# A graph-attention kernel on one core: the second gram moved into the middle of a projection tile

## The chip, the core and the metric

The kernel runs on one core of one Trainium2 chip. The metric is device time in microseconds (us) of one execution; the program is launched once and computes everything, from inputs in DRAM to the output in DRAM. The engines are named as the profile names them: PE is TensorE's matmuls, PEld its weight loads, DVE is VectorE, ACT is ScalarE, POOL is GpSimd, SP is SyncE, which only issues DMAs here. Each engine runs its own list of instructions in order, and waits on semaphores that the others raise.

## The reference

The input `x` has 16 batch elements of 512 x 512 in float32, and `adj` is a 512 x 512 mask. Cut to what matters:

```python
z_l = x @ W_lang.T;  z_g = x @ W_grav.T;  v = x @ W_V.T
zn  = z_l / max(norm(z_l), EPS)
A_l = max(zn @ zn.T, 0) * not_eye                 # second gram: z_l z_l.T, norms from its diagonal
sq  = sum(z_g * z_g)
A_g = exp(-max(sq + sq.T - 2 * z_g @ z_g.T, 0) / (2 sigma^2)) * not_eye    # first gram: z_g z_g.T
K   = w_l * row_normalised(A_l * adj) + (1 - w_l) * row_normalised(A_g * adj)
out = layernorm(x + (K @ v) @ W_O.T)
```

## The kernel before, in words

The width of a tile is 128 rows (T = 4 tiles of 128 to a side of 512). Every product is made of three TensorE passes (high x high, low x high, high x low), since each operand is kept as a high and a low part. One tile of a projection is thus 4 steps of the contraction with 3 matmuls each, 12 matmuls of 128 x 512, and accumulates in one PSUM bank of a ring of four (`ring`). One row of a gram is 12 matmuls too, of 384 columns (rows 0 and 1) or 256 columns (rows 2 and 3), into one of four other banks (`g_bank`): the missing blocks are mirrored from other rows.

The loop is pipelined over the batch. While batch b is finished, the projections of batch b + 1 are computed. For b = 0 to 13 (`batch`, 14 times) TensorE does, in this order: the first gram of b (`gram_g`), projection tile zg 0 of b + 1, a transposition that spreads the half squares of b along a row (`hsq_as_rows`), zg 1, zg 2, the second gram of b (`gram_l`), zg 3, a transposition that spreads the inverse norms of b along a row (`r_as_rows`), four tiles zl, four tiles u, and four tiles of the output of b (`aggregate`). The last two batch elements run in a hand-ordered list of their own (`last_two`), which calls `gram_l` as a plain step.

Two chains leave TensorE and come back to it around the second gram:

- Ahead of it. The second gram writes the same four banks as the first, so each of its rows waits (`exp_arg`) until DVE has read the first gram's row in `exponent` (L850). For that the mirrored blocks must be in the banks: DVE turns the blocks (`diagonals`, L823 and L830), SP stores them to DRAM (`turn_off`, L282), SP and ACT fetch them back (`fetch_off`, L224), ACT copies them into the banks (`copy_mirrors`, L638), and DVE then computes four exponents. ACT takes the copies behind the high parts of zg 0 and zg 1 (L575), DVE the exponents behind their low parts (L747).
- Behind it. DVE reads the diagonal of each row of the second gram (`diagonals`, L823); after row 3 it clamps the squared norms (`clamp_norms`, L882), POOL raises them to the power -1/2 (L1167), ACT widens the result (`widen_r`, L645), and TensorE transposes it (`r_as_rows`, L473, after a wait on `r_widened`). DVE then spreads the row (L841) and POOL scales the mask with it (L1173).

On ACT, `widen_r` stands behind the exponentials of b and ahead of one scaling of `ag` (L662) and of the high part of zg 3. Matmuls of all products have one of three lines: L333, L334, L335. The mixed matrix K goes through DRAM to be turned, and its low part (`kT_lo`, L941) releases the tiles of the output.

Of the kernel before, what the change touches and what calls it, by code (L numbers as in the profile page):

```python
# [101 lines left out]
def graph_attention(nc, x, adj, w_lang, w_grav, w_v, w_o, gate_logit, log_sigma, out):  # L102
    B, N, D = x.shape
    T = N // P
# [14 lines left out]
    with ExitStack() as ctx:  # L119
# [3 lines left out]
        def sem(name):  # L123
            return ctx.enter_context(nc.semaphore(name))

        def hi_lo(name):
            return sb(name + "_hi", [P, T, D], F32R), sb(name + "_lo", [P, T, D], F32R)

        wgT, wlT, wvo = hi_lo("wgT"), hi_lo("wlT"), hi_lo("wvo")
        xT, zg, zl, kT = hi_lo("xT"), hi_lo("zg"), hi_lo("zl"), hi_lo("kT")  # L130
# [59 lines left out]
        stream_ready, hi_written, evacuated = sem("stream_ready"), sem("hi_written"), sem("evacuated")  # L190
# [128 lines left out]
        def _(pe):  # L319
# [5 lines left out]
            def transposed(bank, blocks):  # L325

                for j, blk in enumerate(blocks):
                    last = nc.tensor.transpose(bank[:, j * P:(j + 1) * P], blk, ident[:, :])  # L328
                return last

            def product_step(psum, left, right, k):
                (lh, ll), (rh, rl) = left(k), right(k)
                nc.tensor.matmul(psum, lh, rh, start=k == 0, stop=False)  # L333
                nc.tensor.matmul(psum, lh, rl, start=False, stop=False)  # L334
                return nc.tensor.matmul(psum, ll, rh, start=False, stop=k == T - 1)  # L335

            def product(psum, left, right):

                for k in range(T):
                    last = product_step(psum, left, right, k)  # L340
                return last

            def column_block(pair, i):
                return lambda k: tuple(t[:, k, i * P:(i + 1) * P] for t in pair)

            def whole_row(pair):
                return lambda k: tuple(t[:, k, :] for t in pair)

            def project(bank, kind, i):

                if kind == "zg":
                    last = product(bank[:, :], column_block(wgT, i), whole_row(xT))
                elif kind == "zl":
                    last = product(bank[:, :], column_block(wlT, i), whole_row(xT))
                else:
                    last = product(bank[:, :], column_block(xT, i), whole_row(wvo))
                last.then_inc(stream_ready, 1)

            def gram_row(z, i, rows_done):

# [51 lines left out]
            for n, (kind, i) in enumerate(PROLOGUE):  # L412
                if kind == "zg":
                    continue
                bank = ring[n % RING]
                claim_bank(n)
                if (kind, i) == ("zl", 0):

                    pe.wait_ge(start_evacuated, len(START))
                elif (kind, i) == ("wvo", 0):  # L420

                    pe.wait_ge(wv_split, T)
                    pe.wait_ge(whole_split, T)
                elif (kind, i) == ("u", 0):

                    pe.wait_ge(evacuated, PROLOGUE.index(("wvo", T - 1)) + 1)
                if kind == "wvo":
                    product(bank[:, :], column_block(wv, i), whole_row(woT)).then_inc(stream_ready, 1)
                else:
                    project(bank, kind, i)  # L430

            class Steps:
# [43 lines left out]
                def project(self, kind, i):  # L476
                    bank = self.begin((kind, 1, i))
                    if (kind, i) == ("zg", 0):
                        pe.wait_ge(whole_split, self.b * T + 2 * T)
                    project(bank, kind, i)  # L480

                def transpose_k(self, db, i):

                    bank = self.begin(("kT", db, i))
                    pe.wait_ge(k_ready, (self.b + db) * T + (i + 1))
                    transposed(bank, [al[:, i, j * P:(j + 1) * P] for j in range(T)]).then_inc(stream_ready, 1)
# [12 lines left out]
            def batch(b, parity, stream):  # L499
                s = Steps(b, stream)  # L500

                s.gram_g(0)
                s.project("zg", 0)
                s.hsq_as_rows(0)
                s.project("zg", 1)
                s.project("zg", 2)
                s.gram_l(0)
                s.project("zg", 3)
                s.r_as_rows(0)
                for i in range(T):  # L510
                    s.project("zl", i)
                for i in range(T):
                    s.project("u", i)
                for i in range(T):
                    s.aggregate(0, i, parity, by_dma=True)

            def last_two(b, stream):
# [37 lines left out]
                for i in range(T):  # L555
                    s.aggregate(1, i, 1)
                    if i + 2 < T:
                        s.transpose_k(1, i + 2)

            all_batches(pe, batch, last_two)  # L560

        @block.scalar
        def _(act):
# [40 lines left out]
            class Steps:  # L604
# [16 lines left out]
                def copy_off(self, db, diag_read, done, row_tiles=range(T)):  # L621

                    for i in row_tiles:
                        mine = [s for s, (a, _) in enumerate(OFF_BLOCKS) if a == i]
                        j0 = OFF_BLOCKS[mine[0]][1]
                        act.wait_ge(diag_read, (self.b + db) * T + (i + 1))
                        nc.scalar.activation(off[:, mine[0]:mine[-1] + 1, :],
                                             g_bank[i][:, j0 * P:(j0 + len(mine)) * P]
                                             .rearrange("p (c n) -> p c n", n=P), ACT.Copy).then_inc(done, 1)

                def copy_mirrors(self, which, done, banks):

                    act.wait_ge(off_loaded, self.b * (32 * QN) + (16 * QN) * (("g", "l").index(which) + 1))
                    mirrored = off_wide.rearrange("p (b s i) -> p s b i", b=QN, i=Q)
                    for j in banks:
                        mine = [s for s, (_, c) in enumerate(OFF_BLOCKS) if c == j]
                        i0 = OFF_BLOCKS[mine[0]][0]
                        nc.scalar.activation(  # L638
                            g_bank[j][:, i0 * P:(i0 + len(mine)) * P].rearrange("p (s b i) -> p s b i", b=QN, i=Q),
                            mirrored[:, mine[0]:mine[-1] + 1, :, :], ACT.Copy).then_inc(done, 1)  # L640
# [102 lines left out]
        def _(dve):  # L743
# [62 lines left out]
            class Steps:  # L806
# [12 lines left out]
                def diagonals(self, db, rows_done, factor, col, done, row_tiles=range(T), turned=None):  # L819

                    for i in row_tiles:
                        dve.wait_ge(rows_done, self.rows(db, i))
                        nc.vector.scalar_tensor_tensor(  # L823
                            out=diag_out[:, i, :], in0=g_bank[i][:, i * P:(i + 1) * P], scalar=factor,
                            in1=ident[:, :], op0=ALU.mult, op1=ALU.mult, accum_out=col[:, i:i + 1])\
                            .then_inc(done, 1)
                        if turned is not None:
                            mine = [s for s, (a, _) in enumerate(OFF_BLOCKS) if a == i]
                            j0 = OFF_BLOCKS[mine[0]][1]
                            nc.vector.transpose(  # L830
                                off_wide.rearrange("p (d s i) -> p s d i", d=QN, i=Q)[:, mine[0]:mine[-1] + 1],
                                g_bank[i][:, j0 * P:(j0 + len(mine)) * P]).then_inc(turned, 1)
# [391 lines left out]
```

## Time and profile before

| | us |
|---|---|
| median of three runs | 969.12 |
| lowest, highest | 967.76, 969.14 |
| the profiled execution, its own time | 971.3 |
| its span, first to last instruction | 969.6 |
| PE busy | 956.4 (99%) |
| DVE busy | 699.6 (72%) |
| ACT busy | 323.6 (33%) |
| POOL busy | 146.3 (15%) |

All rows come from the one profiled execution, and all their times count from the start of its span. A row of a timeline has the start in us, the duration in us, the engine, the line, the operation, the tile written and the tiles read, and the count; at its end, in brackets, the time for which the engine was idle before it and what ended that. Matmuls overlap: a matmul of 512 columns is shown as 0.39 us long, yet the next one starts 0.23 us after it, so the time that TensorE needs is read from the starts.

### The profile page before, as it was taken

The numbers are of one execution on the slowest core, as the hardware profiler recorded it, in microseconds if no ns is written. First come the engines' busy times: TensorE is split into PE (matmuls) and PEld (weight loads), VectorE is DVE, ScalarE is ACT, GpSimd is POOL, SyncE is SP. The second block draws the span as 40 slices with busy tenths as digits, with TensorE's granted clock in tenths as the row PEclk, the third lists the DMA queues.
The fourth block names the chain that finished last, engine by engine and source line by source line (L and its number), as shares of the span: only waits on it lengthen the run. The fifth ranks groups of instructions, "written<-read, shape, count | busy, mean of one in ns | idle before, by whom it ended". The sixth has DMA issues, their size and how long they took to land.

```text
span 969.6 us, 13226 instructions
## 1 busy us (share of the span) xinstructions
PE 956.4 (99%) x4802; PEld 827.4 (85%) x4802; DVE 699.6 (72%) x1954; ACT 323.6 (33%) x632; POOL 146.3 (15%) x155
## 2 busy tenths in 40 slices
PE   9999999999999999999999999999999999999997
PEld 7888888988888888888888889888888988889885
DVE  4567768767785777858677786777858767685588
ACT  5333243232422423243232432423233232432331
POOL 2002120021200212110021200212101121200231
PEclk9999999999999999999999999999999999999999
DMA  8322353442534434353442534434344442533001
GB/s 218 86 61 80 100 144 101 114 154 86 120 109 114 147 101 119 108 141 99 120 143 81 136 105 119 146 98 122 107 114 126 120 131 93 136 98 120 1 23 66
DMA packets 215872, 106.78 MB, mean 110 GB/s; under 512 B 140544, under 2 KB 187648, under 8 KB 215808
## 3 DMA queue, kind: packets, MB, share of 16 engines
q1 hardware_dynamic: 189504, 92.04, 34.1%
q10 hardware_dynamic: 26304, 13.90, 4.9%
q8 instruction: 38, 0.62, 0.3%
q14 instruction: 26, 0.21, 0.1%
HBM read 63.44 MB, written 42.47 MB: 109 GB/s over the span
## 4 chain that ended last, share of the span: by engine, by line
PE 90%; DVE 5%; DMA 3%; issue 1%; ACT 0%; POOL 0%; ACTq 0%; POOLq 0%; SPq 0%; DVEq 0%
PE ring L333 22%; PE ring L334 22%; PE ring L335 22%; PE g_bank L333 8%; PE g_bank L335 8%; PE g_bank L334 8%; DMA off<-off_turned 1%; DMA off_turned<-off 1%; DMA k_turned<-ag 1%; PE g_bank L328 1%; DVE al L928 1%; DVE al L905 0%; DVE bn L966 0%; DVE kT_lo L761 0%; DMA y<-in_x_dram 0%
## 5 line engine op out<-in xcount | busy, mean ns | idle before, releaser
L747 DVE TENSOR_TENSOR zg_lo<-ring,zg_hi 128x512 fp32r<-128x512 f32 x64 | 43.9, 690 | 103.3 <-ACT zg_hi L575 103.2
L1180 POOL TENSOR_TENSOR rstd<-var_eps,neg_half 128x1 f32<-128x1 f32 x64 | 41.5, 650 | 416.7 <-DVE var_eps L974 416.7
L333 PE MATMUL ring<-xT_hi,wgT_hi 128*128 128x512 f32 x256 | 102.0, 398 | 0.0
L333 PE MATMUL ring<-xT_hi,wlT_hi 128*128 128x512 f32 x256 | 101.1, 395 | 0.0
L334 PE MATMUL ring<-xT_lo,wgT_hi 128*128 128x512 f32 x256 | 100.1, 391 | 0.0
L335 PE MATMUL ring<-xT_hi,wgT_lo 128*128 128x512 f32 x256 | 99.8, 390 | 0.0
L334 PE MATMUL ring<-xT_lo,wlT_hi 128*128 128x512 f32 x256 | 99.7, 390 | 0.0
L335 PE MATMUL ring<-xT_hi,wlT_lo 128*128 128x512 f32 x256 | 99.7, 390 | 0.0
L333 PE MATMUL ring<-wvo_hi,xT_hi 128*128 128x512 f32 x256 | 99.7, 389 | 0.0
L335 PE MATMUL ring<-wvo_hi,xT_lo 128*128 128x512 f32 x256 | 99.6, 389 | 0.0
L334 PE MATMUL ring<-wvo_lo,xT_hi 128*128 128x512 f32 x256 | 99.6, 389 | 0.0
L1173 POOL TENSOR_TENSOR mask_r<-mask,row 128x512 f32<-128x512 f32 x63 | 80.2, 1307 | 52.3 <-DVE row L841 52.3
L333 PE MATMUL g_bank<-zl_hi 128*128 128x384 f32 (+1 forms) x256 | 79.3, 310 | 4.2 <-DVE ag L850 4.2
L333 PE MATMUL g_bank<-zg_hi 128*128 128x384 f32 (+1 forms) x256 | 79.2, 309 | 0.0
L335 PE MATMUL g_bank<-zg_hi,zg_lo 128*128 128x384 f32 (+1 forms) x256 | 79.1, 309 | 0.0
L335 PE MATMUL g_bank<-zl_hi,zl_lo 128*128 128x384 f32 (+1 forms) x256 | 79.1, 309 | 0.0
L334 PE MATMUL g_bank<-zl_lo,zl_hi 128*128 128x384 f32 (+1 forms) x256 | 79.0, 309 | 0.0
L334 PE MATMUL g_bank<-zg_lo,zg_hi 128*128 128x384 f32 (+1 forms) x256 | 79.0, 309 | 0.0
L747 DVE TENSOR_TENSOR zl_lo<-ring,zl_hi 128x512 fp32r<-128x512 f32 x64 | 43.5, 681 | 33.5 <-ACT zl_hi L575 33.3
L1167 POOL TENSOR_TENSOR r<-nsq_max,neg_half 128x4 f32<-128x4 f32 x16 | 16.9, 1056 | 328.4 <-DVE nsq_max L882 328.4
L575 ACT ACTIVATE zl_hi<-ring 128x512 fp32r<-128x512 f32 x64 | 37.9, 593 | 80.2 <-PE ring L335 80.2
L575 ACT ACTIVATE zg_hi<-ring 128x512 fp32r<-128x512 f32 x64 | 38.2, 597 | 68.4 <-PE ring L335 66.6
(126 smaller groups left out, 2211.9 us busy)
## 6 DMA issues: line engine op xcount, KB each, us to landing
xb<-in_x_dram SPq DMA_DIRECT2D x60, 256.0 KB, 4.6
out_dram<-y SPq DMA_DIRECT2D x60, 256.0 KB, 2.0
k_turned<-ag SPq DMA_DIRECT2D x56, 256.0 KB, 2.5
y<-in_x_dram SPq DMA_DIRECT2D x14, 1024.0 KB, 7.1
off_turned<-off SPq DMA_DIRECT2D x28, 384.0 KB, 2.3
al<-k_turned SPq DMA_DIRECT2D x112, 64.0 KB, 2.3
al<-k_turned ACTq DMA_DIRECT2D x112, 64.0 KB, 2.6
off<-off_turned SPq DMA_DIRECT2D x56, 96.0 KB, 2.4
```

The lines of the kernel that those rows point to most:

```text
L328: last = nc.tensor.transpose(bank[:, j * P:(j + 1) * P], blk, ident[:, :])
L333: nc.tensor.matmul(psum, lh, rh, start=k == 0, stop=False)
L334: nc.tensor.matmul(psum, lh, rl, start=False, stop=False)
L335: return nc.tensor.matmul(psum, ll, rh, start=False, stop=k == T - 1)
L575: nc.scalar.activation(pair[0][:, i, :], bank[:, :], ACT.Copy).then_inc(hi_written, 1)
L747: nc.vector.tensor_tensor(pair[1][:, i, :], bank[:, :], pair[0][:, i, :].bitcast(F32), ALU.subtract).then_inc(evacuated, 1)
L928: nc.vector.scalar_tensor_tensor(out=al[:, i, :], in0=al[:, i, :], scalar=scale_l[:, i:i + 1], in1=ag[:, i, :], op0=ALU.mult, op1=ALU.add) ...
L1167: nc.gpsimd.tensor_tensor(r[:, :], nsq_max[:, :], neg_half[:, :], ALU.pow).then_inc(r_ready, 1)
L1173: nc.gpsimd.tensor_tensor(mask_r[:, i, :], mask[:, i, :], row[:, :], ALU.mult)\
L1180: nc.gpsimd.tensor_tensor(rstd[:, i:i + 1], var_eps[:, i:i + 1], neg_half[:, 0:1], ALU.pow)\
```

## The change

The four rows of the second gram move from ahead of tile zg 3 into the middle of it, between the second and the third of its four contraction steps. The waits that each gram row has, the bank that the tile claims and the transposition behind the tile stay as they are. The last two batch elements are left alone; the rest of the diff only gathers the operands of a projection into a helper.

```diff
+            def operands(kind, i):
+                if kind == "zg":
+                    return column_block(wgT, i), whole_row(xT)
+                if kind == "zl":
+                    return column_block(wlT, i), whole_row(xT)
+                return column_block(xT, i), whole_row(wvo)
+
             def project(bank, kind, i):
...
+                product(bank[:, :], *operands(kind, i)).then_inc(stream_ready, 1)
...
+                def project_around(self, kind, i, between):
+
+                    bank = self.begin((kind, 1, i))
+                    for k in range(T // 2):
+                        product_step(bank[:, :], *operands(kind, i), k)
+                    between(0)
+                    for k in range(T // 2, T):
+                        last = product_step(bank[:, :], *operands(kind, i), k)
+                    last.then_inc(stream_ready, 1)
...
                 s.project("zg", 2)
-                s.gram_l(0)
-                s.project("zg", 3)
+                s.project_around("zg", 3, s.gram_l)
                 s.r_as_rows(0)
```

## Rows read from the trace of the kernel before

**Rows 1.** The page: an engine's busy us (share of the span) xinstructions.

```profile
PE 956.4 (99%) x4802; PEld 827.4 (85%) x4802; DVE 699.6 (72%) x1954; ACT 323.6 (33%) x632; POOL 146.3 (15%) x155
```

**Rows 2.** Waits: engine, tile, line <- releaser: us in total, times, longest.

```profile
PE g_bank L333 <- DVE ag L850: 4.2, 3, 1.6
```

**Rows 3.** Timeline of PE, second gram and tile zg 3, regular batch at 122 us.

```profile
128.84 0.39 PE L335 MATMUL ring<-xT_hi,wgT_lo 128*128 128x512 f32 x1
129.06 0.33 PE L333 MATMUL g_bank<-zl_hi 128*128 128x384 f32 x1
129.24 0.34 PE L334 MATMUL g_bank<-zl_lo,zl_hi 128*128 128x384 f32 x1
...
136.12 0.40 PE L333 MATMUL ring<-xT_hi,wgT_hi 128*128 128x512 f32 x1
...
137.50 0.39 PE L333 MATMUL ring<-xT_hi,wgT_hi 128*128 128x512 f32 x1
...
138.87 0.27 PE L473 MATMUL ring<-ident,r_wide 128*128 128x128 f32 x1
138.90 0.48 PE L333 MATMUL ring<-xT_hi,wlT_hi 128*128 128x512 f32 x1
```

**Rows 4.** Timelines of DVE, POOL and ACT, same batch, behind the second gram.

```profile
136.32 0.29 DVE L823 SCALAR_TENSOR_TENSOR diag_out<-g_bank,ident 128x128 bf16<-128x128 f32 x1 [0.38 <-PE g_bank L335]
...
136.98 1.01 POOL L1167 TENSOR_TENSOR r<-nsq_max,neg_half 128x4 f32<-128x4 f32 x1 [19.43 <-DVE nsq_max L882]
...
138.02 0.31 ACT L645 ACTIVATE r_wide<-r 128x128 f32<-128x128 f32 x1 [6.32 <-POOL r L1167]
```

**Rows 5.** Timelines of ACT and PE, first and last of the 14 regular batches.

```profile
80.16 0.31 ACT L645 ACTIVATE r_wide<-r 128x128 f32<-128x128 f32 x1 [6.44 <-POOL r L1167]
...
80.89 0.27 PE L473 MATMUL ring<-ident,r_wide 128*128 128x128 f32 x1
...
838.63 0.31 ACT L645 ACTIVATE r_wide<-r 128x128 f32<-128x128 f32 x1 [6.32 <-POOL r L1167]
...
839.48 0.27 PE L473 MATMUL ring<-ident,r_wide 128*128 128x128 f32 x1
```

**Rows 6.** Timelines of ACT and PE near the end: the late transposition of r.

```profile
937.35 0.31 ACT L645 ACTIVATE r_wide<-r 128x128 f32<-128x128 f32 x1 [1.70 <-POOL r L1167]
...
937.72 0.33 PE L473 MATMUL ring<-ident,r_wide 128*128 128x128 f32 x1
937.88 0.82 PE L371 MATMUL g_bank<-ident,off 128*128 128x128 f32 x6
```

**Rows 7.** Timeline of PE: the three late starts of the second gram.

```profile
302.76 0.39 PE L335 MATMUL ring<-xT_hi,wgT_lo 128*128 128x512 f32 x1
304.75 0.44 PE L333 MATMUL g_bank<-zl_hi 128*128 128x384 f32 x1 [1.61 <-DVE ag L850]
305.03 0.34 PE L334 MATMUL g_bank<-zl_lo,zl_hi 128*128 128x384 f32 x1
...
479.89 0.45 PE L333 MATMUL g_bank<-zl_hi 128*128 128x384 f32 x1 [0.97 <-DVE ag L850]
...
713.64 0.45 PE L333 MATMUL g_bank<-zl_hi 128*128 128x384 f32 x1 [1.58 <-DVE ag L850]
```

**Rows 8.** The page, DMA issues: count, KB each, median us from issue to landing.

```profile
off_turned<-off SPq DMA_DIRECT2D x28, 384.0 KB, 2.3
```

**Rows 9.** Timeline of SP's queue: store and fetch of the blocks ahead of 304.75.

```profile
295.48 0.33 SPq L282 DMA_DIRECT2D off_turned<-off  x1
300.33 0.80 SPq L224 DMA_DIRECT2D off<-off_turned  x2
```

**Rows 10.** Windows: stretch, its us, busy us (count) of PE, PEld, DVE, ACT, POOL, clock, DMA share, GB/s.

```profile
298.00:316.00 18.00, 16.39 (x90) 14.42 (x89) 11.12 (x41) 6.58 (x15) 1.01 (x1) 1.00 0.51 104
```

**Rows 11.** Timelines of DVE and PE: first low part of K, first output tile.

```profile
157.61 0.69 DVE L941 TENSOR_TENSOR kT_lo<-al,kT_hi 128x512 fp32r<-128x512 f32 x1
...
160.76 0.39 PE L333 MATMUL ring<-u_odd_hi,kT_hi 128*128 128x512 f32 x1
```

More of the change, by code:

```diff
@@ L347, in whole_row @@
                 return lambda k: tuple(t[:, k, :] for t in pair)
-            def project(bank, kind, i):
[L351 to L357, printed above, removed]
+            def operands(kind, i):
[4 more added lines that the diff above has]
+                return column_block(xT, i), whole_row(wvo)
+            def project(bank, kind, i):
+                product(bank[:, :], *operands(kind, i)).then_inc(stream_ready, 1)
             def gram_row(z, i, rows_done):
```

## The prediction, made before the changed kernel ran

> **What bounds the kernel now.** I read the page's busy shares first: PE is busy for 956.4 us, 99% of the span [rows 1]. So time can only change where TensorE idles or issues other work, and the change issues the same matmuls as before. The list of waits comes next. Its largest sum for PE is 4.2 us in three waits, the longest 1.6, for the exponents ahead of the second gram [rows 2]; the few others lie at the start and the end, where the change does nothing. The transposition of r stands nowhere in that list, so in all 14 regular batches the inverse norms are there when TensorE comes to it. How narrowly, only the timelines tell, and they decide this case: the moved gram is covered by half a tile more ahead of it, and covers the chain behind it by half a tile less.
>
> **Half a tile.** In the batch at 122 us tile zg 3 starts at 136.12, its seventh matmul at 137.50, and the transposition behind it at 138.87 [rows 3]. Its two halves take 1.38 and 1.37 us, 2.75 in all. The gram begins at 129.06 and ends, counted by starts, at 136.12: 7.06 us. Gram and tile share no bank, and the passage from tile to gram shows no gap (128.84 to 129.06 is the tile's pace, 129.06 to 129.24 the gram's), so one more passage costs nothing in itself.
>
> **What it removes: waits ahead of the gram.** Three of 14 batches have one [rows 7]. In the first of them the gram could have started one matmul pitch, 0.23, after the last matmul of zg 2: at 302.99. It started at 304.75, 1.76 late; the row shows 1.61 of it as idle, since a matmul's modelled end lies 0.15 behind its pitch. With the same 0.15 the other two, 0.97 and 1.58 idle, were 1.12 and 1.73 late. After such a wait the second matmul follows at 0.28 instead of 0.18 (304.75 to 305.03; 129.06 to 129.24 in rows 3), so refilling the pipe adds some 0.11 each. The three cost 1.87 + 1.23 + 1.84 = 4.94 us. The first comes from one slow round trip: the blocks' store takes 2.3 us from issue to landing in the median [rows 8], and here the fetch behind it goes out 4.85 us after the store [rows 9], some 2.5 late. With 1.38 us of zg 3 ahead of the gram the lateness falls to 0.38, 0 and 0.35; with the refill 0.49 + 0 + 0.46 = 0.95 stays. Saved: 4.0 us, in this execution. In the other 11 batches nothing is saved, since nothing waits.
>
> **What it adds: a wait behind the gram.** The chain back to TensorE starts at the end of the gram's row 3, and I measure it from 136.12, the start that follows the gram. DVE reads the diagonal at 136.32, having been idle for 0.38 until PE ended; POOL, idle for 19.43 us until DVE has clamped the norms, works from 136.98 for 1.01; ACT, idle for 6.32 us before, widens at 138.02 for 0.31 and ends at 138.33 [rows 4]. Every link was idle before it, so the chain is pure latency: it moves with the gram's end and doesn't shrink because the gram comes later. From the end of ACT to TensorE one late transposition gives the price: ACT ends at 937.66, the transposition starts at 937.72 [rows 6], 0.06. The transposition can thus start 138.39 - 136.12 = 2.27 us after the gram. Before, the whole tile offered 2.75, and 0.48 was to spare. Now the second half offers 1.37 to 1.38, and TensorE stands for 0.89 us, in each batch. ACT starts r_wide 0.85 ahead of the transposition in this batch [rows 3, 4] and in the last regular one [rows 5], and 0.84 or 0.85 in the eleven others of the kind; in the first batch it is 0.73 [rows 5], so that one has 0.12 less to spare and waits 1.01. The sum is 13 x 0.89 + 1.01 = 12.6 us.
>
> Queued behind the waiting transposition, in order on the same engine, are all of zl, u and the output tiles. Nothing overtakes it, and as TensorE is the bound, no slack elsewhere gives the time back.
>
> The refill after each new wait is a thing the trace of before doesn't show in just this place. From below it costs nothing; from above, the late transposition is followed by the next start at 0.16 (937.88, rows 6) where 0.03 is normal (138.90, rows 3), so 0.13. The refill at the gram, 0.11, lies between, but a transposition is followed by a slow first tile matmul even without a wait, so part is paid already. I take 0.08, 14 x 0.08 = 1.1 us (ends 0 and 1.8).
>
> The Trainium skill ("TensorE: Matmul & The Clock Gate", section "Single matmul latency") gives a lone warm matmul a constant of some 166 ns beside its columns, which back-to-back matmuls hide from one another; paid in full at 14 new waits, that would be 2.3 us, and the loss 14.9 instead of 13.7. The rows above show 0.11 to 0.13 at a wait, so the trace charges less.
>
> **What moves along at no cost.** No DMA moves on a queue. ACT's high part of zg 3 stays behind r_wide and one scaling, which keep their distance from the gram's end; DVE does the low part behind it, ahead of the row of r; all this is as late against the gram as before. What starts from the gram's end and must return to TensorE later (mirrored blocks, masks, K) loses 2.75 - 2.27, some 0.4 us, of its cover. The tightest of these returns I find is K: kT_lo of the first row ends at 158.30 and the first output tile starts at 160.76 [rows 11], 2.46 to spare, so 2.0 is left. That cover costs nothing unless a round trip through DRAM is as slow as that of rows 9 (2.5 over the median): then 0.5 us each. The clock stays: in the stretch with the 1.61 us wait it was granted at 1.00 (2.4 GHz) [rows 10], and the new waits are shorter.
>
> **Sum.** 12.6 + 1.1 - 4.0 = +9.7 us against the profiled execution's own time: 971.3 + 9.7 = 981.0 (span 969.6, 1.7 around it). The median of the runs shown is 2.2 us below that time. If this is a fixed price of profiling, the median goes to 978.8. If instead the other runs had fewer slow round trips (2.2 / 1.65 is 1.3 of the three), less is saved, 1.7 x 1.33 = 2.3 us, and the median goes to 969.1 + 13.7 - 2.3 = 980.5. I take 979.8, between them and nearer the second, since the runs shown differ among themselves by 1.4 us, about the price of one such wait.
>
> **Rivals.**
> - *Not slower: slow round trips are common in unprofiled runs, and the half tile ahead of the gram catches them.* The place is the start of the gram, the price saved is 4.0 / 3 = 1.33 per slow trip, and it decides once more than 13.7 / 1.33, 10 of the 14 batches, have one. With 11, 969.1 + 13.7 - 14.6 = 968.2. For it speaks only that they happen at random; against it, 3 of 14 in the profile, and runs no slower than it. Chance 0.03.
> - *The chain behind the gram hides after all*, because a link starts early once DVE comes to the gram with less queued. Then only the saving stays, 969.1 - 4.0 = 965.1, or about 972 if half of each wait vanishes (6.9 of 13.7 less some 4.0). Against it: DVE waited for PE, 0.38 us, ahead of the last diagonal already, and POOL and ACT were idle [rows 4]. Chance 0.04, half of it below the bound of no change or within it.
> - *More is lost:* the shorter cover of K and of the mirrored blocks turns slow round trips into new waits, 0.5 us each, and the refill costs its upper end. With four such trips: 979.8 + 2.0 + 0.7 = 982.5. For it: three slow trips in one queue's 14; against it: 2.0 us of cover left. Chance 0.10.
> - *The forecast as summed:* 0.83. That the matmuls aren't in the order that the diff says has no chance worth a number: TensorE runs its list in order.
>
> **How the numbers follow.** The wait per batch is known to some 0.05 (0.7 in all), the refill to 0.8, the saving lies between 1.3 and 4.0, and 1.4 separates the runs. Low: 14 x 0.84, no refill, 4.0 saved, 969.1 + 11.8 - 4.0 = 976.9; high: the third rival and the spread of the runs, 983.0. I give 976.5 to 983.0, which leaves the first two rivals and some of the third out. A measurement of this kernel tells a change from none at about 0.2%, 1.9 us. Slower by more than that: forecast, third rival and half the second, 0.95; within it 0.03, faster 0.02, shared by the first two rivals.
>
> **What would show it.** In the changed kernel's waits PE (or its weight load) should stand at the transposition of r, released by ACT's r_wide, in 14 batches with 0.6 to 0.9 us each (the idle time counts from the modelled end of a matmul, some 0.15 after its pitch). From the start behind the gram to the transposition I expect 2.27 us in the timeline, and for an undisturbed batch a period about 0.97 longer than before. The waits ahead of the gram should fall below 1 us in all. POOL's work at 1.01 and ACT's at 0.31 should be unchanged, the clock at 1.00. It is wrong if the transposition follows the half tile without a gap, or if a wait for DVE or DMA shows in zl, u or the output tiles.

## The result, and the profile after

The changed kernel takes 978.48 us (978.43 to 978.75, 4 runs), the kernel before 968.44 (967.72 to 969.14, 4 runs). The ratio is 1.0106, 95% interval 1.0093 to 1.0118: slower by 10.0 us. The forecast was 979.8, the range 976.5 to 983.0. One of the eight runs of a later version, with three quarters of the tile at both places, took 3418.92 us for a reason that no trace shows, and the ratio below is without it.

The lists of waits changed places. For the changed kernel (engine, tile and line, releaser: us in total, times, longest; lines behind the new function are 9 higher than before, and differ by a few in the experiments):

```profile
PE ring L473 <- ACT r_wide L654: 10.1, 14, 0.8
...
PE ring L333 <- DVE kT_lo L756: 1.0, 1, 1.0
```

The three waits for the exponents [rows 2] are gone, and in their stead PE waits for ACT's `r_wide` in each of the 14 regular batches; the wait of 1.0 at the end was there before. The page of the changed kernel gives, line by line, the chain of work that ended last. It holds links of the r chain (the clamped norms raised by POOL, the widening by ACT), where that of the kernel before named the trip of the blocks (`off_turned`, `off`) with 1% each:

```profile
PE ring L333 23%; PE ring L334 23%; PE ring L335 23%; PE g_bank L335 8%; PE g_bank L333 8%; PE g_bank L334 8%; POOL r L1176 1%; PE ring L473 1%; PE g_bank L328 0%; DMA y<-in_x_dram 0%; ACT r_wide L654 0%; DVE diag_out L832 0%; DVE off L839 0%; DVE al L937 0%; PE ring L328 0%
```

The batch that answers to [rows 3, 4], in timelines of PE, then of DVE, POOL and ACT:

```profile
130.09 0.39 PE L335 MATMUL ring<-xT_hi,wgT_lo 128*128 128x512 f32 x1
130.32 0.33 PE L333 MATMUL g_bank<-zl_hi 128*128 128x384 f32 x1
...
137.37 0.40 PE L333 MATMUL ring<-xT_hi,wgT_hi 128*128 128x512 f32 x1
...
138.53 0.39 PE L335 MATMUL ring<-xT_hi,wgT_lo 128*128 128x512 f32 x1
139.64 0.33 PE L473 MATMUL ring<-ident,r_wide 128*128 128x128 f32 x1 [0.72 <-ACT r_wide L654]
139.73 0.47 PE L333 MATMUL ring<-xT_hi,wlT_hi 128*128 128x512 f32 x1
```

```profile
137.58 0.29 DVE L832 SCALAR_TENSOR_TENSOR diag_out<-g_bank,ident 128x128 bf16<-128x128 f32 x1 [0.38 <-PE g_bank L335]
...
138.03 0.13 DVE L891 TENSOR_SCALAR nsq_max<-nsq 128x4 f32<-128x4 f32 x1
138.23 1.01 POOL L1176 TENSOR_TENSOR r<-nsq_max,neg_half 128x4 f32<-128x4 f32 x1 [20.79 <-DVE nsq_max L891]
139.28 0.31 ACT L654 ACTIVATE r_wide<-r 128x128 f32<-128x128 f32 x1 [7.68 <-POOL r L1176]
```

From the start behind the gram (137.37) to the transposition (139.64) it is 2.27 us, the chain as read before the change, link by link. The half tile fills 1.38 of it, TensorE is late by 0.89. The next start follows at 0.09 where it was 0.03 [rows 3], 0.06 of refill (the time until matmuls follow each other at their pace again). ACT's `r_wide` starts at 139.28 in the second batch and at 846.10 in the last regular one, 12 periods apart: 58.90 us each, all within 58.89 to 58.93. Before, these were 138.02 [rows 4] and 838.63 [rows 5]; less the 4.94 that the three late batches cost, that is 57.97 each. So a batch costs 0.93 more.

### The profile page after: what moved, and what is told of

Its sections match the earlier page's. It is cut to its first block, busy times and chain, and to the rows that moved or that the text cites. A ratio compares the mean times of both kernels' runs of the same rounds, so it can differ in the third digit from the quotient of the medians.

```text
span 976.6 us, 13226 instructions
## 1 busy us (share of the span) xinstructions
PE 957.4 (98%) x4802; PEld 825.4 (85%) x4802; DVE 700.2 (72%) x1954; ACT 321.8 (33%) x632; POOL 146.4 (15%) x155
## 4 chain that ended last, share of the span: by engine, by line
PE 94%; DVE 2%; POOL 2%; issue 1%; DMA 0%; ACT 0%; POOLq 0%; SPq 0%; DVEq 0%
PE ring L333 23%; PE ring L334 23%; PE ring L335 23%; PE g_bank L335 8%; PE g_bank L333 8%; PE g_bank L334 8%; POOL r L1176 1%; PE ring L473 1%; PE g_bank L328 0%; DMA y<-in_x_dram 0%; ACT r_wide L654 0%; DVE diag_out L832 0%; DVE off L839 0%; DVE al L937 0%; PE ring L328 0%
## 5 line engine op out<-in xcount | busy, mean ns | idle before, releaser
L832 DVE SCALAR_TENSOR_TENSOR diag_out<-g_bank,ident 128x128 bf16<-128x128 f32 x128 | 36.2, 285 | 42.8 <-PE g_bank L335 42.5
```

The lines of the kernel that those rows point to most:

```text
L832: nc.vector.scalar_tensor_tensor(out=diag_out[:, i, :], in0=g_bank[i][:, i * P:(i + 1) * P], scalar=factor, in1=ident[:, :], op0=ALU.mult, ...
```

## The experiments

Theory: the r chain takes 2.27 us from the gram's end, and what the tile behind the gram doesn't cover, TensorE waits. Rival: a tile left half done and taken up again costs by itself. The first four runs share their runs of the kernel before (median 968.51), the next four theirs (968.75).

**Both moves: the transposition of r between the halves of zl 0.**

```diff
-                s.r_as_rows(0)
-                for i in range(T):
+                s.project_around("zl", 0, s.r_as_rows)
+                for i in range(1, T):
                     s.project("zl", i)
```

> The changed kernel, with the transposition of r moved as well: from ahead of tile zl 0 to between its two halves. Theory (the r chain back to TensorE, 2.27 us, is longer than the half tile behind the gram, 1.38): the transposition now comes 1.38 + 1.38 = 2.76 us after the gram, as late as before the change, so the 14 waits vanish while the gram keeps its half tile ahead. Taking 14 x 0.93 and 0.1 for the first batch from 978.5 gives 965.4 us, about 3 below the kernel before, or up to 2 more if the K chain, whose cover shrinks by 1.38 to some 1.1 us, is now caught by slow DMA round trips. Rival (leaving a tile half done and coming back to it is what costs, 0.93 us per passage of this sort): the waits don't matter, a second split tile adds again, 978.5 + 13 = 991; at the least 978.5.

Measured: 965.64 us (965.15 to 965.97), ratio to before 0.9963, interval 0.9950 to 0.9977. Its list of waits has neither r nor the exponents, only those at the start and the end:

```profile
PE g_bank L378 <- POOL ident L1160: 1.6, 1, 1.6
PE ring L333 <- DVE kT_lo L756: 1.0, 1, 1.0
PE g_bank L328 <- DMA y<-in_x_dram: 0.2, 1, 0.2
```

In its second batch ACT and PE again stand as before the change, 0.85 apart:

```profile
138.65 0.31 ACT L654 ACTIVATE r_wide<-r 128x128 f32<-128x128 f32 x1 [7.68 <-POOL r L1176]
...
139.50 0.27 PE L473 MATMUL ring<-ident,r_wide 128*128 128x128 f32 x1
139.52 0.48 PE L333 MATMUL ring<-xT_hi,wlT_hi 128*128 128x512 f32 x1
```

Two split tiles in a batch, and no loss: the rival falls. This version is faster than both kernels: it takes 0.2 to 0.5% less than the one before.

**The gram after one, or after three, of the four steps of zg 3.**

```diff
-                    for k in range(T // 2):
+                    for k in range(1):          # 3 in the other run
                         product_step(bank[:, :], *operands(kind, i), k)
                     between(0)
-                    for k in range(T // 2, T):
+                    for k in range(1, T):
```

> The changed kernel with the gram after 1 of the 4 steps of zg 3 (0.69 us ahead, 2.07 behind). Theory: the transposition waits 2.27 - 2.07 = 0.20 us, with 0.05 of refill 0.25 per batch, 3.6 us in all over the 965.4 us of a run without any wait, so 969.0; slow round trips ahead of the gram, about two per run, cost 1.2 instead of 1.87 each: 971 us. Rival (the split itself costs): as the changed kernel, 978.5 us.

> The changed kernel with the gram after 3 of the 4 steps of zg 3 (2.07 us ahead, 0.69 behind). Theory: the transposition waits 2.27 - 0.69 = 1.58 us, with 0.05 of refill 1.63 per batch, 22.9 us over 965.4: 988.3 us. Rival (the split itself costs): as the changed kernel, 978.5 us.

Measured: 970.07 us (ratio 1.0017, 1.0008 to 1.0026) and 988.19 us (1.0201, 1.0187 to 1.0215). The periods of undisturbed batches are 58.23 and 59.60, that is 0.26 and 1.63 above 57.97, where 0.25 and 1.63 were expected; with the half, 0.93. The added time thus rises by 0.67 and then by 0.70 for each 0.69 us of cover taken from behind the gram. With a quarter ahead, the list of waits names r only once, with 0.2 in the first batch: the others are late by 0.2, of which idle time shows some 0.15 less. By the starts the chain takes 2.26 us there too (136.82 to 139.08). With three quarters ahead, PE in the second batch:

```profile
140.90 0.39 PE L335 MATMUL ring<-xT_hi,wgT_lo 128*128 128x512 f32 x1
142.70 0.33 PE L473 MATMUL ring<-ident,r_wide 128*128 128x128 f32 x1 [1.41 <-ACT r_wide L654]
```

**The changed order, with the chain starting a row earlier.**

```diff
+                if b:
+                    s.clamp_norms(0, T - 2)      # waits for rows 0 to 2 of the gram
+                    dve.wait_ge(r_clamped, b + 1)
                 s.scale_of_ag(0)
                 s.diagonals(0, gl_rows, 1.0, nsq, gl_diag, [3], turned=gl_off)
-                s.clamp_norms(0)
+                if not b:
+                    s.clamp_norms(0)
```

> The changed kernel's order on TensorE, untouched; on DVE the clamp of the norms goes ahead of the diagonal of the gram's row 3 (in batches 1 to 13), so that the fourth row tile uses the norms of the batch before: that part of the result is not the reference's. The r chain starts 1.44 us sooner (a row of 256 columns) and can be back 0.83 us after the gram, less than the 1.38 of the half tile. Theory: 13 of the 14 waits vanish, 965.4 + 1.0 for the first batch = 966.4 us, up to 2 more if the K chain is caught by slow round trips. Rival (the split itself, or the gram's later place for any other reason than r): the time stays at 978.5 us.

Measured: 969.23 us (966.7 to 970.8). TensorE's list is that of the changed kernel, and 9.3 us are gone, so the waits for r were the loss. It is 0.8 above the upper end of what was expected. In its profiled run, of 969.03 us, the list of waits says why:

```profile
PE ring L333 <- DVE kT_lo L950: 2.0, 2, 1.5
...
PE ring L473 <- ACT r_wide L654: 0.8, 1, 0.8
```

The 0.8 is the first batch, left as it was; the 2.0 are two late returns of K, in the 6th and the 13th batch, which lengthen two periods by 2.6 us: 965.4 + 1.0 + 2.6 = 969.0. K is late because the blocks of the second gram, which K needs, were late on their way through DRAM. The fetch follows the store by 4.52 and 4.32 us in these two batches, where it is 2.33 to 2.35 in the others, and in the 6th the way on from the fetch takes 0.9 longer than in the 5th:

```profile
370.10 0.34 SPq L282 DMA_DIRECT2D off_turned<-off  x1
374.62 0.79 SPq L224 DMA_DIRECT2D off<-off_turned  x2
...
777.77 0.35 SPq L282 DMA_DIRECT2D off_turned<-off  x1
782.09 0.78 SPq L224 DMA_DIRECT2D off<-off_turned  x2
```

With both moves, where K has as little cover, no store of these blocks was late (2.33 to 2.36). Its reserve, from the end of the first `kT_lo` to the first output tile, was 1.37 to 1.46 us in 11 batches (332.57 to 333.95 in the 5th), but 0.21 to 0.80 in the 1st, 6th and 11th. What made the two stores late stays open.

**Only the transposition moved, the gram where it was.**

```diff
                 s.gram_l(0)
                 s.project("zg", 3)
-                s.r_as_rows(0)
+                s.project_around("zl", 0, s.r_as_rows)
```

> The kernel before, with the gram ahead of tile zg 3 where it was, and only the transposition of r moved between the halves of zl 0. Theory (the 2.9 us that the version with both moves is faster than before are the waits ahead of the gram, caught by the half tile there): moving r alone changes nothing, since it waited nowhere: 968.5 us, and PE again waits for the exponents in some batches; undisturbed batches keep their period of 57.97 us. Rival (the gain came from r's later place, or from the second split): 965.6 us.

Measured: 967.75 us (966.0 to 969.7), ratio 0.9988, 0.9978 to 0.9999. Three batches wait for the exponents again, and the rest keep 57.97:

```profile
PE g_bank L333 <- DVE ag L860: 2.5, 3, 1.1
```

So the gain of both moves, 2.9 us, is for the larger part the half tile ahead of the gram. Some 1 us is left for r's move alone, by an interval that ends just short of no change. That 1 us can't lie in the undisturbed batches, whose period is unchanged. In the profiled run the three late batches were less late (1.1 idle at most, where [rows 7] have 1.61), and the fetch followed the late stores by 4.43 and 4.45 us, for 4.85 before; whether r's move has a part in that is open.

**A quarter, and three quarters, at both places.**

> The gram after 1 of the 4 steps of zg 3, and the transposition of r after 1 of the 4 steps of zl 0. The chain has 2.07 + 0.69 = 2.76 us again, so no wait for r in either theory of the gain. If the gain is the catching of slow round trips, a quarter catches less of each: a late start of 1.76 falls to 1.07 and with the refill costs 1.18 instead of 1.87; about two of them per run: 965.4 + 2.4 = 967.8 us, scattered over some 2 us. Rival (the gain came from r's later place): 965.6 us as with the halves, tightly.

> The gram after 3 of the 4 steps of zg 3, the transposition of r after 3 of the 4 steps of zl 0: 2.07 us more ahead of the gram than before, 2.76 behind it. No wait at either end of the gram: 965.4 us as long as K comes back in time. Its reserve ahead of the first output tile was 1.38 us with the halves and falls to 0.69; a slow round trip there (2.5 us late) would cost 1.8. So 965.4 to 969 us, with waits for kT_lo if above 966.5. Were the cover that the gram needs ahead of it still short with a half, this version would be below 965.

The edit is `range(1)`, or `range(3)`, in the version with both moves. Measured: 966.64 us (966.0 to 968.6) and 965.75 us (ratio to before 0.9973, 0.9963 to 0.9984). With a quarter, the time lies between theory and rival; what decides is the list of waits, where two short waits for the exponents are left (0.6 us in all) that the half doesn't have. With three quarters there is none, and no wait for K is listed. The smallest reserve of K was 0.18 us there, in the 6th batch; the late tiles above show 0.15, so nothing was left. Three quarters are no better than the half: what there was to catch, the half caught.

**The gram between the halves of zg 2.**

```diff
-                s.project("zg", 2)
-                s.project_around("zg", 3, s.gram_l)
+                s.project_around("zg", 2, s.gram_l)
+                s.project("zg", 3)
```

> The gram between the halves of zg 2, a tile earlier, with zg 3 whole behind it: 1.37 us less ahead than before, 1.38 more behind. Theory (covers on both sides of the gram must each exceed a fixed chain): no wait for r; the exponents are ready 0.11 us after the first one ends, 128.57 in the batch at 122 us, where the gram would now start at 127.69, so it waits 0.88 in all 14 batches, with the refill 0.99 each, 13.9 us over 965.4, and slow round trips, about two per run, come on top with 2.2 us each: 983.5 us. Rival (a split tile around the gram costs 0.93, wherever it stands): 978.5 us with slow trips left in, 982, but no waits of PE for the exponents beyond the slow batches.

Measured: 1073.59 us. I missed this by 90 us. The expected wait ahead of the gram is there, 14 times (0.71 idle in the second batch, 0.87 counted from the pitch), but so is another, larger one, for r:

```profile
PE ring L473 <- ACT r_wide L654: 63.1, 14, 4.6
PE g_bank L333 <- DVE ag L859: 12.0, 14, 2.6
```

The timeline of DVE shows what I had left out:

```profile
137.58 0.08 DVE L875 DVE_READ_ACCUMULATOR ag<-ag,mask 128x1 f32 x1
144.49 0.69 DVE L756 TENSOR_TENSOR zg_lo<-ring,zg_hi 128x512 fp32r<-128x512 f32 x1 [6.83 <-ACT zg_hi L584]
145.10 0.28 DVE L832 SCALAR_TENSOR_TENSOR diag_out<-g_bank,ident 128x128 bf16<-128x128 f32 x1
...
149.43 0.13 DVE L891 TENSOR_SCALAR nsq_max<-nsq 128x4 f32<-128x4 f32 x1
```

DVE's list has the low part of zg 2 ahead of the gram's diagonals and of most of the masking. A split zg 2 ends after the gram, DVE stands idle for 6.83 us in front of it, and the masks and diagonals that used to run beside the gram run after it. The gram ends at 142.27 by PE's starts, the clamp comes at 149.43, 7.2 us later, where the changed kernel has 0.7 (138.03 after 137.37). Zg 3 could be split without this only because its low part stands behind the clamp in that list.

**The r chain longer by one operation, TensorE's list as before.**

```diff
                 pool.wait_ge(r_clamped, b + 1)
+                if b < B - 2:
+                    nc.gpsimd.tensor_tensor(r_twice[:, :], nsq_max[:, :], neg_half[:, :], ALU.pow)
```

> The kernel before, TensorE's list untouched (no split tile), with POOL computing the power -1/2 twice in each of the 14 regular batches, first into a tile that nobody reads: the r chain grows by one operation of 1.01 us, from 2.27 to 3.28. Theory (the whole tile zg 3 covers 2.75 us of it, 0.48 to spare): TensorE is 0.53 us late at the transposition of r in each batch (0.65 in the first), with 0.06 of refill 8.4 us in all: 968.6 + 8.4 = 977.0 us, period of an undisturbed batch 57.97 + 0.59 = 58.56, and the waits for exponents stay. Rival (TensorE's loss in the changed kernel comes from the split tile, the chain of r has slack to spare): 968.6 us, unchanged.

Measured: 975.42 us against 969.85 in its own runs of the kernel before, ratio 1.0058, 1.0041 to 1.0075. The periods of its undisturbed batches are 58.52 to 58.55, so 0.57 was added where 0.59 was expected (the second power starts 0.98 us behind the first, not 1.01):

```profile
PE ring L474 <- ACT r_wide L646: 4.8, 14, 0.5
PE g_bank L334 <- DVE ag L851: 3.6, 3, 1.6
```

No tile is split here, and TensorE waits for r in all 14 batches: the reserve behind the gram before was 0.48 us, no more. The median is 1.6 below the expected 977.0; the profiled run, with its three waits ahead of the gram, took 977.7. The medians differ by 5.6 us (4.0 to 7.3 by the interval), where the periods make 14 x 0.57 + 0.1 = 8.1. The other 2.5 would have to be late grams that cost less in the runs without a trace; that is not shown.

## Why the prediction was right

- *The wait behind the gram.* Expected 0.89 us per batch with the chain at 2.27, measured 0.89 and 2.27. That every link was idle and so moved with the gram held: ACT was idle for 7.68 us ahead of `r_wide` instead of 6.32, and the chain is no shorter for it. The sweep gives the same line at three points, and the longer chain gives it from the other side. So the mechanism was right, and not only the number.
- *The refill.* Taken as 0.08, measured as 0.06 at the next start and 0.04 in the period (0.93 less 0.89). The Trainium skill's constant of some 0.166 ("TensorE: Matmul & The Clock Gate", section "Single matmul latency") would be nearly three times that: a wait here doesn't cost the whole of a lone matmul's latency. Wait and refill make 0.93 per batch in the periods, 14 x 0.93 and 0.1 for the first batch 13.1 us, where 13.7 was forecast.
- *The saving.* Of 4.94 us in the profile before, 0.95 was to remain; none did. That the half tile took 1.38 off each wait fits the forecast; that nothing remained is luck, since the trips through DRAM were shorter in this execution. In the 5th batch it takes 8.47 us from the store (295.48 in [rows 9]) to the first exponent before the change, and 8.04 in the changed kernel, 0.43 less, where 0.38 was to remain; in the 12th it is 0.98 less. The rows are the first exponent before, then store, first exponent and gram after:

```profile
303.95 2.73 DVE L850 SCALAR_TENSOR_TENSOR ag<-g_bank,hsq,row 128x512 f32<-128x512 f32 x4 [1.40 <-ACT g_bank L638]
```

```profile
298.11 0.33 SPq L282 DMA_DIRECT2D off_turned<-off  x1
306.15 2.73 DVE L859 SCALAR_TENSOR_TENSOR ag<-g_bank,hsq,row 128x512 f32<-128x512 f32 x4 [1.60 <-ACT g_bank L647]
307.02 0.38 PE L333 MATMUL g_bank<-zl_hi 128*128 128x384 f32 x1
```

Before, the gram came 0.80 behind the start of the first exponent (304.75 in [rows 7]); 306.95 was thus possible here, and the gram started at its pitch, 307.02. The saving in the profile is 4.9 and not 4.0.

- *The sum, for the profiled executions.* 978.46 - 971.3 = 7.2 us, of which 13.1 - 4.9 = 8.2 is the change; the start was shorter by 1.15 us (the first transposition of hsq at 64.36 instead of 65.51), before any changed instruction runs.
- *How the profile stands to the median.* I had left this between a fixed price of profiling and fewer late grams. The profiled run of the changed kernel took 978.46 beside a median of 978.48, so there is no fixed price. The start, 1.15 shorter, and fewer or shorter late grams are left for the difference; the runs without a trace don't show how it divides. Without any of the changed waits a run takes 978.5 - 13.1 = 965.4, which the version with both moves met (965.64). Hence the late grams cost the kernel before some 3.1 us in a run of median length, 13.1 - 3.1 = 10.0. The forecast was 1.3 too high; 0.7 of that is the kernel before, with 968.44 for the 969.12 of the runs shown. The reading that came true, by itself, gave 980.5, with the loss at 13.7 and the late grams at 2.3. The weight on the fixed price, which isn't there, brought the forecast 0.7 nearer to the result: luck as well.
- *The rivals.* Late grams are not spread at random, as I had put it: the 5th, 8th and 12th batch have them in the kernel before, with only r's transposition moved and with the longer chain; the quarter at both places shows the 5th and 12th, the quarter with r left the 12th. They stay at most three of 14 and could not outweigh the loss. The returns of K cost nothing in the changed kernel, where no store of the second gram's blocks was late (2.33 to 2.35), so the slow trip that the third rival needs did not come up in the profiled execution. The prediction read K's reserve, 2.46, from one batch: in the 4th and 11th of the same profile it was 0.99 and 1.02, and in the 11th of the changed kernel 1.00. In the run with the early chain, with 0.9 us less cover and two late stores, it did not suffice.

## What to carry to other kernels

A step that TensorE runs between two dependences on other engines has cover on both sides, and moving it gives to one side what it takes from the other: read the reserve of both chains in the timeline before moving it, here 0.48 us behind against 1.38 to be given away. Read it in all repetitions, for a reserve behind a trip through DRAM differs from one to the next (that of K from 0.99 to 2.52 us in one profile). An engine that never waits may still be half a microsecond from waiting, and the list of waits doesn't say so; the distance between the end of the releasing instruction and the start of the released one does. If both sides are short, move the consumer as well, and look through the in-order lists of the other engines for what stands behind the tile that will now end later.

## What the runs showed of the hardware

The waits of 0.72 us per batch left TensorE's granted clock at 0.999 of full, and so did 1.41 us per batch with three quarters ahead. Waits of 4.5 us did not. In the run with the gram inside zg 2, the windows (stretch, length, busy us and count by engine, clock, DMA share, GB/s) and PE's timeline behind the wait:

```profile
134.00:146.00 12.00, 11.29 (x67) 10.22 (x66) 5.17 (x12) 3.74 (x9) 0.00 (x0) 1.00 0.48 75
146.00:151.00 5.00, 0.54 (x3) 0.12 (x1) 3.49 (x19) 0.61 (x3) 1.01 (x1) 0.98 0.13 51
151.00:154.27 3.27, 3.23 (x8) 2.59 (x9) 1.56 (x10) 2.58 (x5) 0.52 (x1) 0.51 0.49 162
154.27:160.00 5.73, 5.73 (x27) 4.71 (x26) 3.00 (x7) 2.63 (x7) 4.52 (x4) 1.00 0.63 186
160.00:168.00 8.00, 8.00 (x37) 6.64 (x36) 7.83 (x18) 1.80 (x3) 0.00 (x0) 1.00 0.24 82
```

```profile
151.04 0.48 PE L473 MATMUL ring<-ident,r_wide 128*128 128x128 f32 x1 [4.50 <-ACT r_wide L654]
...
152.17 0.63 PE L335 MATMUL ring<-xT_hi,wlT_lo 128*128 128x512 f32 x1
152.60 0.63 PE L333 MATMUL ring<-xT_hi,wlT_hi 128*128 128x512 f32 x1
...
154.51 0.40 PE L335 MATMUL ring<-xT_hi,wlT_lo 128*128 128x512 f32 x1
154.74 0.40 PE L333 MATMUL ring<-xT_hi,wlT_hi 128*128 128x512 f32 x1
```

After the wait the clock is granted at 0.51 and the matmuls start 0.43 us apart, the pace of 1.2 GHz; from 154.27 on it is 1.00, and they start 0.23 apart, that of 2.4 GHz. In the kernel before, the matmul that answers to the one at 154.51 is this:

```profile
140.82 0.39 PE L335 MATMUL ring<-xT_hi,wlT_lo 128*128 128x512 f32 x1
```

From the transposition to it are 3.47 us here and 1.95 there (138.87 in [rows 3]), so this wait costs 1.5 us beyond itself, the refill included. With 4.65 for the wait (4.50 idle and the 0.15 that idle time leaves out) and 0.98 ahead of the gram that makes 7.1 of the 7.2 us by which its common periods (65.2) exceed 57.97. The 14 waits are not alike in this: 6 to 14 of the starts behind them come at the slow pace, which costs 1.3 to 2.9 us.

I had taken the late trips through DRAM for chance, but those ahead of the gram return in the same batches of several versions. In two of the three the store of the blocks is late: from store to fetch 4.85 us in the 5th batch and 4.82 in the 12th before the change, 4.22 and 4.07 in the changed kernel, where 2.3 is the median; in the other versions it is 2.88 to 4.77 in these two batches. In the 8th the store is not late (2.32 in both kernels) but the fetch is: before the change ACT's copies start 5.26 us after its issue (473.51 to 478.77), having waited 1.93 for it, while in the batch before they wait for no DMA. What makes these trips late was not tried.
